# Values before projection steps in every unit of the attention ring of a decoder layer

## The chip, the core and the metric

The kernel runs on one core of a Trainium2 chip. Its engines have one instruction stream each: TensorE (PE in the profile, its weight loads PEld), VectorE (DVE), ScalarE (ACT), GpSimd (POOL) and SyncE (SP), which issues the DMAs. The metric is the device time of one execution in microseconds (us), lower is better; a comparison uses the median of several runs.

## What is computed

A pre-norm decoder layer on `x` of 4 x 1024 x 1024 (batch, tokens, width), in float32. The part that matters here is the first:

```python
x = x + attn(layernorm(x))     # 16 query heads, 2 key/value heads, head width 64, causal
# q, k, v = x wq.T + bq, x wk.T + bk, x wv.T + bv
# out = softmax(causal(q k.T / 8)) v ;  attn = out wo.T
x = x + fp8_product(layernorm(x), ctx)   # quantised to fp8 values
x = x + expert_choice_ffn(layernorm(x))  # 16 experts, top-k tokens of each
```

## The kernel before

Attention goes through 32 query tiles `t` of 128 tokens, `b, i = divmod(t, 8)`: `b` is the batch, `i` the tile in it, and causality gives tile `i` (i+1) x 128 keys. The heads of a tile are taken in 8 pairs `p`. A unit `g` is the step of the ring. In the four narrow tiles (`i < 4`) a unit is a pair of heads; in the four wide tiles (`i >= 4`) it is one head, so a pair has two units. That is 96 units a batch and 384 in all.

What one unit asks of each engine:

- TensorE, in `unit`: the scores of unit g+2 (`unit_scores`, lines 760 to 763); the transposes of the probabilities of unit g (`prob_transposes`, 791 or 795), which wait until VectorE has read the transposes of unit g-1 out of PSUM; the projection steps that `fill` gives to this place (731 to 733 for q and k, 747 to 749 for v, 828 to 830 for the output projection); and the values of unit g-1 (`values`, `head_values`, 803 to 805). Every product is three float16 matmuls, high and low parts.
- VectorE: row maxima (`row_max`, 1436 and 1439, or 1443) of unit g+2, the low parts of the transposed probabilities (`prob_low`, 1453 or 1459) of unit g, and once per pair a list of other work (`extras`): layer norm statistics, residuals of the output projection (1480), maxima of the context, and the low parts of q and k (1403, 1393).
- ScalarE: the exponentials (`exponentials`, 1070), the high parts of the transposed probabilities (`prob_high`, 1079 or 1084), the evacuation of a finished pair of values (`evacuate_o`, 1092), and at the end of a pair where a q or k group has ended its evacuation (`evacuate_qk`, 1041, then 1047 or 1053).

The projections of the coming tiles are split into groups of 8 steps (`tile_groups`), and each group has its pairs. All groups share one PSUM bank, `M_BANK`. A q group ends in pairs 1, 2 (tile i=0 and 1) or 1 and 7, a k group in pair 7 of tile 0 and pair 6 of tile 7. Tile 0 and the wide tiles of the last batch have units with no projection step: `fill` does nothing there.

The values of a pair lie in another single bank, `O_BANK`. Before the first values of a pair, TensorE waits until the pair before it is evacuated:

```python
if (i < NARROW or u % 2 == 0) and pair:
    pe.wait_ge(o_ready, pair)
```

`evacuate_o(pair)` signals `o_ready`. On ScalarE its place is fixed. In a narrow tile, iteration `p` is `evacuate_o(pair - 2)`, `exponentials(g + 1)`, `prob_high(g)`, and then `extras(p)`, whose last call is `evacuate_qk` for a group that ended in pair `p`. In a wide tile, with g the first unit of the pair, it is `exponentials(g + 1)`, `prob_high(g)`, `exponentials(g + 2)`, `evacuate_o(pair - 1)`, `prob_high(g + 1)`, `extras(p)`. `evacuate_qk` waits for the last matmul of its group (`qk_done`), and then runs one copy out of PSUM and two (q) or four (k) copies of 64 partitions.

All orders are written by hand; nothing is planned at run time. Each engine goes through its own list in order.

Of the kernel before, what the change touches and what calls it, by code (L numbers as in the profile page):

```python
# [70 lines left out]
def decoder_layer(nc, x, ctx_w, mask, wq, bq, wk, bk, wv, bv, wo, router_w, router_b, expert_w, expert_b, out):  # L71
# [9 lines left out]
    with ExitStack() as ctx:  # L81
# [342 lines left out]
        def unit_of(g):  # L424

            b, u = divmod(g, UNITS)
            if u < NARROW * PAIRS:
                return b * QT + u // PAIRS, u % PAIRS
            u -= NARROW * PAIRS
            return b * QT + NARROW + u // HEADS, u % HEADS  # L430

        def heads_at(g):

            t, u = unit_of(g)
            return t * HEADS + (2 * u + 2 if t % QT < NARROW else u + 1)

        def batch_end(g):

            return g % UNITS >= UNITS - 2 and g < B * UNITS - 2
# [255 lines left out]
        def _(pe):  # L695
# [32 lines left out]
            def qk_step(bank, half, cols, d):  # L728

                toks = slice(half * 512, half * 512 + 512)  # L730
                mm(bank, wT[:, 0, d, cols], xT[:, 0, d, toks], start=(d == 0), stop=False)  # L731
                mm(bank, wT[:, 0, d, cols], xT[:, 1, d, toks], start=False, stop=False)  # L732
                last = mm(bank, wT[:, 1, d, cols], xT[:, 0, d, toks], start=False, stop=(d == DT - 1))  # L733
                if d == DT - 1:
                    last.then_inc(qk_done, 1)
# [4 lines left out]
            def v_step(bank, half, s):  # L740

                cols = slice((HEADS + KV) * HD, (HEADS + 2 * KV) * HD)
                t = 4 * half + s // 2
                toks = slice(t * P, t * P + P)
                own = bank[:, s // 2 * P:s // 2 * P + P]
                for d in range(4 * (s % 2), 4 * (s % 2) + 4):
                    mm(own, xT[:, 0, d, toks], wT[:, 0, d, cols], start=(d == 0), stop=False, skip_group_check=True)
                    mm(own, xT[:, 0, d, toks], wT[:, 1, d, cols], start=False, stop=False, skip_group_check=True)
                    last = mm(own, xT[:, 1, d, toks], wT[:, 0, d, cols], start=False, stop=(d == DT - 1), skip_group_check=True)
                if s == 7:  # L750
                    last.then_inc(v_done, 1)
# [14 lines left out]
            def unit_scores(g):  # L766

                t, u = unit_of(g)
                b, i = divmod(t, QT)
                slot = g % 2  # L770
                if i == 0:
                    pe.wait_ge(q_lo, max(qk_n["k", b, 0], qk_n["q", b, 0, PAIRS - 1]) + 1)
                if i == NARROW:
                    pe.wait_ge(q_lo, max(qk_n["k", b, 1], qk_n["q", b, 1, u // 2]) + 1)
                if i < NARROW:
                    for j in range(2):
                        scores(i, u * 2 + j, j, 2 * slot + j)
                else:
                    scores(i, u, slot, 2 * slot)

            def prob_transposes(g):

                t, u = unit_of(g)
                i = t % QT
                for c in range(2):
                    if g:
                        pe.wait_ge(pT_lo, 2 * g - 1 + c)
                    if i < NARROW:
                        for k in range(i + 1):
                            own = prob[:, g % 2, 512 * c + k * P:512 * c + k * P + P]  # L790
                            last = nc.tensor.transpose(psT[:, 4 * c + k, :], own, id_f[:])
                    else:
                        keys, blocks = parts(i, c)
                        for n, k in enumerate(range(keys.start, keys.stop)):
                            last = nc.tensor.transpose(psT[:, blocks.start + n, :], prob[:, g % 2, k * P:(k + 1) * P], id_f[:])  # L795
                    last.then_inc(pT_done, 1)

            def head_values(i, j, own):

                o = ps[:, O_BANK, j * HD:(j + 1) * HD]  # L800
                vc = slice(j * HD, (j + 1) * HD)
                for t in range(i + 1):
                    mm(o, own(0, t), v_sb[:, t, 0, vc], start=(t == 0), stop=False)  # L803
                    mm(o, own(0, t), v_sb[:, t, 1, vc], start=False, stop=False)  # L804
                    last = mm(o, own(1, t), v_sb[:, t, 0, vc], start=False, stop=(t == i))  # L805
                last.then_inc(pv_done, 1)

            def values(g):

                t, u = unit_of(g)  # L810
                b, i = divmod(t, QT)
                if i in (0, NARROW) and u == 0:
                    pe.wait_ge(v_lo, v_n[b, 1 if i else 0] + 1)
                pair = t * PAIRS + (u if i < NARROW else u // 2)
                if (i < NARROW or u % 2 == 0) and pair:
                    pe.wait_ge(o_ready, pair)
                if i < NARROW:
                    for j in range(2):
                        head_values(i, j, lambda hl, k: pT[:, g % 2, hl, 4 * j + k, :])
                else:  # L820
                    head_values(i, u % 2, lambda hl, k: pT[:, g % 2, hl, k, :])

            def o_step(bank, w, half, d):

                cols = slice(half * 512, half * 512 + 512)
                if d % 4 == 0:
                    pe.wait_ge(oT_loaded, 64 * w + 32 + 8 * d)
                mm(bank, oT[:, 0, d, :], woT[:, 0, d, cols], start=(d == 0), stop=False)  # L828
                mm(bank, oT[:, 0, d, :], woT[:, 1, d, cols], start=False, stop=False)  # L829
                last = mm(bank, oT[:, 1, d, :], woT[:, 0, d, cols], start=False, stop=(d == DT - 1))  # L830
                if d == DT - 1:
                    last.then_inc(wo_done, 1)

            def bank_free(m):

                kind, n = groups[m][:2]
                if kind in "qk":
                    pe.wait_ge(qt_ready, n + 1)
                elif kind == "v":
                    pe.wait_ge(vt_ready, n + 1)  # L840
                else:
                    pe.wait_ge(x1_ready, n + 1)

            def fill(t, p, part, of):

                steps = share.get((t, p), [])
                for m, d in steps[part * len(steps) // of:(part + 1) * len(steps) // of]:
                    kind, n, b, half, arg = groups[m]
                    bank = ps[:, M_BANK, :]
                    if d == 0:  # L850
                        if m:
                            bank_free(m - 1)
                        if kind != "o" and b:
                            pe.wait_ge(xT_loaded, 32 * ((b - 1) * QT + (NARROW if half == 0 else QT)))
                    if kind == "q":
                        qk_step(bank, half, q_cols(arg), d)
                    elif kind == "k":
                        qk_step(bank, half, k_cols, d)
                    elif kind == "v":
                        v_step(bank, half, d)  # L860
                    else:
                        o_step(bank, t - 1, arg, d)

            def unit(g, p, part, of):

                t, u = unit_of(g)
                pe.wait_ge(prob_ready, heads_at(g))
                if g + 2 <= LAST and not batch_end(g):
                    unit_scores(g + 2)
                prob_transposes(g)  # L870
                if batch_end(g) and g % 2:
                    unit_scores(g + 1)
                    unit_scores(g + 2)
                fill(t, p, part, of)
                if g:
                    values(g - 1)

            def attention(t):
                g = first_unit(t)
                for p in range(PAIRS):  # L880
                    if t % QT < NARROW:
                        unit(g + p, p, 0, 1)
                    else:
                        for j in range(2):
                            unit(g + 2 * p + j, p, j, 2)
# [1029 lines left out]
```

## Time and profile before

| | |
|---|---|
| median of 3 runs | 2236.01 us (2235.6 to 2236.24) |
| the profiled execution, its own time | 2233.02 us |
| span of its instructions | 2231.2 us |
| mean granted TensorE clock | 0.978 of full speed |
| attention ring, in the span | from about 126 to 1696 us |
| busy in the whole span: PE, DVE, ACT | 93%, 82%, 59% |

The profile is one execution, and its own time is the one that a sum over its rows is compared with. The start and end of an instruction are in us from the first instruction. A matmul row's length is modelled and includes what overlaps the next one, so the rate of matmuls is read from their starts.

### The profile page before, as it was taken

What the parts mean: (1) busy time and instruction counts of PE and PEld (TensorE: products, weight loads), DVE (VectorE), ACT (ScalarE), POOL (GpSimd) and SP (SyncE); (2) the same over time, 40 slices, a digit from 0 to 9 for tenths busy, and PEclk for the clock granted to TensorE, in tenths of its full rate; (3) what the DMA queues carried; (4) which work ended last, traced back from release to release, by engine and by line L of the source; (5) the groups of instructions that cost most, each with busy time, mean ns of one, the idle gap of its engine ahead of it and who ended that gap; (6) DMA issues with size and microseconds to landing.
All of it is one profiled execution on the core that took longest, in us unless ns stands there. A gap on an engine that the chain in (4) does not pass through costs nothing.

```text
span 2231.2 us, 45986 instructions
## 1 busy us (share of the span) xinstructions
PE 2068.7 (93%) x18402; PEld 1276.5 (57%) x18402; DVE 1824.7 (82%) x3572; ACT 1322.6 (59%) x2866; POOL 422.4 (19%) x313
## 2 busy tenths in 40 slices
PE   4989999998999999889999999999995999999997
PEld 3545566665556666646666664666662455555543
DVE  7658989987788888778888866779997999994569
ACT  5456667766677777666777756677883444442111
POOL 0000000002323221133223112323130000002059
PEclk8989999999999999999999999999998999999999
DMA  7024443323432322224322212324315456530087
GB/s 294 1 71 109 114 109 89 91 74 71 116 81 63 86 55 61 77 62 119 82 63 77 62 49 62 81 67 153 87 44 172 146 181 200 152 112 35 1 294 272
DMA packets 212807, 230.68 MB, mean 103 GB/s; under 512 B 162032, under 2 KB 162160, under 8 KB 212592
## 3 DMA queue, kind: packets, MB, share of 16 engines
q1 hardware_dynamic: 212592, 227.73, 35.4%
q8 instruction: 145, 2.38, 0.4%
q14 instruction: 70, 0.57, 0.1%
HBM read 130.17 MB, written 59.77 MB: 85 GB/s over the span
## 4 chain that ended last, share of the span: by engine, by line
PE 43%; DVE 31%; ACT 9%; issue 7%; DMA 2%; SPq 1%; POOL 0%; DVEq 0%; ACTq 0%
DVE pT L1459 5%; PE ps L795 4%; DVE unread L1443 3%; PE ps L731 3%; PE ps L733 3%; PE ps L732 3%; PE ps L960 3%; PE ps L961 2%; PE ps L962 2%; PE ps L760 2%; PE ps L763 2%; PE ps L924 2%; ACT prob L1070 2%; DVE x2l L1812 2%; PE ps L828 2%
## 5 line engine op out<-in xcount | busy, mean ns | idle before, releaser
L1070 ACT ACTIVATE prob<-ps,ebias,sc 128x512 f32<-128x512 f32 (+7 forms) x512 | 424.9, 835 | 126.9 <-DVE unread L1443 104.1
L1459 DVE SCALAR_TENSOR_TENSOR pT<-ps,pT 128x384 f16<-128x384 f32 (+2 forms) x640 | 351.5, 591 | 72.0 <-ACT pT L1084 70.6
L1084 ACT ACTIVATE pT<-ps 128x384 f16<-128x384 f32 (+2 forms) x640 | 300.9, 525 | 84.6 <-PE ps L795 81.7
L1443 DVE TENSOR_SCALAR_CACHE_REDUCE unread<-ps,sc 128x640 fp8e4<-128x640 f32 (+3 forms) x256 | 275.0, 1074 | 53.9 <-PE ps L763 52.6
L760 PE MATMUL ps<-k_sb,q_sb 128*128 128x512 f16 (+3 forms) x768 | 251.2, 329 | 18.8 <-DVE k_sb L1393 8.6
L795 PE MATMUL ps<-id_f,prob 128*128 128x128 f32 x1664 | 234.6, 277 | 26.0 <-DVE pT L1459 24.7
L763 PE MATMUL ps<-k_sb,q_sb 128*128 128x512 f16 (+3 forms) x768 | 247.7, 328 | 0.0
L803 PE MATMUL ps<-v_sb,pT 128*128 128x64 f16 x2304 | 242.3, 193 | 5.7 <-ACT o_sb L1092 4.6
L804 PE MATMUL ps<-v_sb,pT 128*128 128x64 f16 x2304 | 242.5, 193 | 0.0
L805 PE MATMUL ps<-v_sb,pT 128*128 128x64 f16 x2304 | 242.5, 193 | 0.0
L803 PEld LDWEIGHTS ps<-v_sb,pT 128*128 128x128 f16 x2304 | 209.5, 98 | 51.1 <-ACT o_sb L1092 8.9
L804 PEld LDWEIGHTS ps<-v_sb,pT 128*128 128x128 f16 x2304 | 205.6, 98 | 40.9
L731 PE MATMUL ps<-xT,wT 128*128 128x512 f16 x576 | 222.3, 386 | 4.4 <-DVE wT L1331 3.8
L732 PE MATMUL ps<-xT,wT 128*128 128x512 f16 x576 | 221.8, 385 | 0.0
L733 PE MATMUL ps<-xT,wT 128*128 128x512 f16 x576 | 221.4, 384 | 0.0
L1092 ACT ACTIVATE o_sb<-ps,rinv 128x64 f32<-128x64 f32 x512 | 132.9, 314 | 143.7 <-PE ps L805 125.0
L795 PEld LDWEIGHTS ps<-id_f,prob 128*128 128x128 f32 x1664 | 185.0, 141 | 55.4 <-DVE pT L1459 41.8
L805 PEld LDWEIGHTS ps<-v_sb,pT 128*128 128x128 f16 x2304 | 205.9, 98 | 0.0
L828 PE MATMUL ps<-woT,oT 128*128 128x512 f16 x512 | 194.9, 381 | 6.4 <-ACT qt L1041 2.5
L829 PE MATMUL ps<-woT,oT 128*128 128x512 f16 x512 | 194.8, 380 | 0.0
L830 PE MATMUL ps<-woT,oT 128*128 128x512 f16 x512 | 194.7, 380 | 0.0
L962 PE MATMUL ps<-w_e,x3T 128*128 128x512 f16 x512 | 194.0, 379 | 0.0
(237 smaller groups left out, 4327.9 us busy)
## 6 DMA issues: line engine op xcount, KB each, us to landing
cx<-in_ctx_dram SPq DMA_DIRECT2D x64, 512.0 KB, 4.4
x<-in_x_dram SPq DMA_DIRECT2D x32, 512.0 KB, 3.7
x_dram<-x SPq DMA_DIRECT2D x32, 512.0 KB, 3.3
x1l<-x_dram SPq DMA_DIRECT2D x32, 512.0 KB, 3.3
x_dram<-x1l SPq DMA_DIRECT2D x29, 512.0 KB, 2.6
x2l<-x_dram SPq DMA_DIRECT2D x28, 512.0 KB, 5.3
out_dram<-x2l SPq DMA_DIRECT2D x28, 512.0 KB, 3.9
xa<-in_x_dram SPq DMA_DIRECT2D x24, 512.0 KB, 4.4
```

The source lines that it names most:

```text
L731: mm(bank, wT[:, 0, d, cols], xT[:, 0, d, toks], start=(d == 0), stop=False)
L732: mm(bank, wT[:, 0, d, cols], xT[:, 1, d, toks], start=False, stop=False)
L760: mm(bank, q, k_sb[:, j, 0, c:c + n], start=True, stop=False)
L763: last = mm(bank, q, k_sb[:, j, 1, c:c + n], start=False, stop=True)
L795: last = nc.tensor.transpose(psT[:, blocks.start + n, :], prob[:, g % 2, k * P:(k + 1) * P], id_f[:])
L803: mm(o, own(0, t), v_sb[:, t, 0, vc], start=(t == 0), stop=False)
L804: mm(o, own(0, t), v_sb[:, t, 1, vc], start=False, stop=False)
L805: last = mm(o, own(1, t), v_sb[:, t, 0, vc], start=False, stop=(t == i))
L1070: A(prob[:, slot, 512 * j:512 * j + width], src, ACT.Exp, scale=col(CEXP), bias=ebias[:, slot, j:j + 1], accum_out=rsum[:, h:h + 1]).then_ ...
L1084: A(pT[:, slot, 0, keys, :], psT[:, blocks, :], ACT.Copy, scale=P_SCALE).then_inc(pT_hi, 1)
L1443: V.tensor_scalar(unread[:, 0:(i + 1) * P], flat(src)[:, 0:(i + 1) * P], col(NEXP), LIMIT, ALU.mult, ALU.min, accum_out=ebias[:, slot, 0:1 ...
L1459: V.scalar_tensor_tensor(out=pT[:, slot, 1, keys, :], in0=psT[:, blocks, :], scalar=P_SCALE, in1=pT[:, slot, 0, keys, :], op0=ALU.mult, op ...
```

## The change

In `unit`, the values of the unit one place back are issued ahead of the projection steps of this unit. No instruction is added or removed, on any engine, and no wait is; ScalarE, VectorE, GpSimd and SyncE keep their lists as they are.

```diff
                 if batch_end(g) and g % 2:
                     unit_scores(g + 1)
                     unit_scores(g + 2)
-                fill(t, p, part, of)
                 if g:
                     values(g - 1)
+                fill(t, p, part, of)
```

## Rows read from the trace of the kernel before

**Rows 1.** The ring's stretch: busy us of PE, PEld, DVE, ACT, POOL; granted clock.
```profile
126.00:1696.00 1570.00, 1486.36 (x14984) 968.87 (x14984) 1303.51 (x2719) 1099.43 (x2573) 326.11 (x265) 0.99 0.32 84
```

**Rows 2.** Waits in the ring: who for whom, us in total, times, longest.
```profile
ACT o_sb L1092 <- PE ps L805: 125.0, 74, 4.3
...
ACT qt L1041 <- PE ps L733: 73.0, 52, 4.0
...
PEld ps L795 <- DVE pT L1459: 41.8, 96, 2.2
...
PEld ps L791 <- DVE pT L1453: 22.8, 23, 3.2
...
PEld ps L791 <- DVE pT L1459: 17.1, 27, 3.2
...
PEld ps L803 <- ACT o_sb L1092: 8.9, 13, 2.2
```

**Rows 3.** TensorE in order of time, tile 10 (i=2), units 1 and 2.
```profile
616.97 0.38 PE L733 MATMUL ps<-xT,wT 128*128 128x512 f16 x1
617.19 0.19 PE L803 MATMUL ps<-v_sb,pT 128*128 128x64 f16 x1
...
617.71 0.33 PE L760 MATMUL ps<-k_sb,q_sb 128*128 128x384 f16 x1
...
619.13 0.38 PE L828 MATMUL ps<-woT,oT 128*128 128x512 f16 x1
```

**Rows 4.** ScalarE in order of time behind the end of that q group.
```profile
617.39 0.78 ACT L1041 ACTIVATE qt<-ps,bqk,sc 128x512 f32<-128x512 f32 x1 [0.76 <-PE ps L733]
...
619.50 0.52 ACT L1092 ACTIVATE o_sb<-ps,rinv 128x64 f32<-128x64 f32 x2
```

**Rows 5.** ScalarE behind the end of a k group, tile 8 into tile 9.
```profile
566.46 0.78 ACT L1041 ACTIVATE qt<-ps,bqk,sc 128x512 f32<-128x512 f32 x1 [0.43 <-PE ps L733]
...
569.84 0.52 ACT L1092 ACTIVATE o_sb<-ps,rinv 128x64 f32<-128x64 f32 x2
```

**Rows 6.** TensorE in order of time, tile 0, units 2 and 3.
```profile
143.45 0.22 PE L760 MATMUL ps<-k_sb,q_sb 128*128 128x128 f16 x1
...
146.15 0.23 PE L803 MATMUL ps<-v_sb,pT 128*128 128x64 f16 x1 [1.98 <-ACT o_sb L1092]
```

**Rows 7.** Tile 9 (i=1), units 3 to 5: ScalarE, VectorE, TensorE.
```profile
584.32 0.78 ACT L1041 ACTIVATE qt<-ps,bqk,sc 128x512 f32<-128x512 f32 x1 [4.05 <-PE ps L733]
...
588.63 0.69 DVE L1453 SCALAR_TENSOR_TENSOR pT<-ps,pT 128x512 f16<-128x512 f32 x1 [2.23 <-ACT pT L1079]
...
594.17 0.65 PE L791 MATMUL ps<-id_f,prob 128*128 128x128 f32 x4 [0.65 <-DVE pT L1453]
```

**Rows 8.** Tile 13 (i=5), unit 3: ScalarE, and TensorE behind its transposes.
```profile
753.66 0.51 ACT L1092 ACTIVATE o_sb<-ps,rinv 128x64 f32<-128x64 f32 x2
...
754.01 0.38 PE L731 MATMUL ps<-xT,wT 128*128 128x512 f16 x1
```

**Rows 9.** TensorE in tile 28 (i=4), its last unit.
```profile
1535.11 0.20 PE L803 MATMUL ps<-v_sb,pT 128*128 128x64 f16 x1 [0.29 <-ACT o_sb L1092]
```

**Rows 10.** Tile 13, a q group's end and two units on: ScalarE, VectorE, TensorE.
```profile
755.51 0.78 ACT L1041 ACTIVATE qt<-ps,bqk,sc 128x512 f32<-128x512 f32 x1 [0.58 <-PE ps L733]
...
759.11 1.02 DVE L1459 SCALAR_TENSOR_TENSOR pT<-ps,pT 128x384 f16<-128x384 f32 x2 [0.67 <-ACT pT L1084]
...
759.72 0.55 PE L795 MATMUL ps<-id_f,prob 128*128 128x128 f32 x3
```

**Rows 11.** Four short stretches, columns as in the first group.
```profile
548.00:552.00 4.00, 1.94 (x19) 1.06 (x17) 3.89 (x7) 1.92 (x6) 3.84 (x3) 1.00 0.00 0
552.00:556.00 4.00, 3.78 (x11) 1.43 (x11) 3.89 (x11) 1.55 (x4) 1.60 (x1) 0.57 0.00 0
208.00:212.00 4.00, 1.85 (x23) 1.21 (x21) 3.23 (x7) 1.92 (x6) 0.00 (x0) 1.00 0.83 293
212.00:216.00 4.00, 4.00 (x38) 2.33 (x37) 3.86 (x11) 2.06 (x5) 0.00 (x0) 1.00 0.21 86
```

## The prediction

> **What bounds the kernel now.** I read the page first, then the ring by itself, its waits, and a few units in order of time. In the ring TensorE is busy for 1486 of 1570 us, ScalarE for 1099 [rows 1]. So work only moved on TensorE can win back no more than the 84 us in which TensorE is idle there, and any new wait on TensorE is paid nearly in full. The waits say where the idle time is: mostly ahead of the transposes, which wait for VectorE to free their banks: 39.9 us in the narrow tiles (line 791) and 41.8 us in the wide ones (line 795). For the evacuation of `O_BANK` the values wait hardly at all, 8.9 us in 13 places, while ScalarE waits 125 us for the values, and 73 us for the ends of q and k groups [rows 2]. In today's order the projection steps stand between the transposes and the values; they are what gives ScalarE time to free `O_BANK`.
>
> **The change part by part.** No instruction comes or goes and the DMA queues keep their order, so engine work costs nothing. The seams on TensorE are only permuted: a projection matmul is followed by the next work 0.22 us after its start whether that is values (616.97 to 617.19) or scores. Between two transposes of successive units lies the same work as before. What changes is who waits.
>
> *1. Values behind a group's end, narrow tiles.* In a narrow tile ScalarE's list runs: evacuate the q or k group that ended in unit g-1, then `evacuate_o` of pair g-2, then the rest. The values in unit g need that `evacuate_o`. Before, TensorE had scores, transposes and 2.6 us of projection steps (12 x 0.22) ahead of them; now only scores and transposes. The sum, from rows of tile 10: ScalarE begins the q evacuation 0.42 us after the start of the group's last matmul (616.97 to 617.39), and its `evacuate_o` ends 2.63 us later (617.39 to 619.50 + 0.52) [rows 3, 4]. That is 3.05 us after the last matmul. TensorE gets to the values after 0.22 us and scores plus transposes, 1.42 us at i=2 (617.71 to 619.13), so it waits 3.05 - 0.22 - 1.42 = 1.41 us. At i=0 scores plus transposes take some 0.6 (143.45 to 146.15 is 2.70, less 1.98 of idle time and the last transposes' overlap) [rows 6]: a wait of 2.2. For i=1 and 3 I take even steps: 1.0 and 1.85, waits of 1.83 and 0.98. Unit 0 of tile i=4 (one head, estimated 1.2) waits 1.6. A k group takes 3.90 us to the end of `evacuate_o` (566.46 to 570.36) [rows 5], so 4.10 - 1.0 = 3.10.
>
> This price is not only argued: tile 0 has no projection step in unit 3, so there the values already follow the transposes behind a q group's end, and they wait 1.98 us [rows 6].
>
> Per batch `tile_groups` gives nine such ends: 2 x 2.2 (tile i=0), 3.10 (its k, felt in tile 1), 2 x 1.83, 1.41, 2 x 0.98 (felt at the first and third unit of tile 3), 1.6: 16.2 us. Four batches make 65, less 2 us that stand in tile 0 and about 1 in the first unit of tile 28, which has no projection step either: 62 us gross.
>
> Not all of it lasts, because some transposes behind such an end wait already, and a TensorE that is late waits less there. I followed tile 9 behind its second q group (ScalarE's copy out of PSUM at 584.32): VectorE's low part comes at 588.63, and the transposes of unit 5 at 594.17, held by VectorE [rows 7]. That is 9.85 us after the copy. In the new order TensorE alone would need 2.7 to the values, then values, projection steps, scores and transposes, values, steps, scores: about 10.2. So the 1.83 us shrink to 0.35, and 0.3 for the group's later end. Where nothing waits now, as in tile 10, the whole amount stays. Bounds: 62 if none is absorbed, 22 if all of the 39.9 us are. I take 34, a little over half.
>
> *2. Values in the wide tiles.* There `evacuate_o` of the last pair stands behind an exponential of the next. In tile 13 it ends at 754.17, while the transposes leave TensorE free for values at 754.01 [rows 8]: 0.16 us of waiting, and where the order is already so, in the last unit of tile 28, 0.29 are measured [rows 9]. With 0.22 for each pair with projection steps in tiles i=4 to 6 (72 in three batches, 18 in the last): 20 us. At i=7 the longer unit should cover it; bounds 0 and 30 x 0.29 = 9, I take 0.
>
> *3. Group ends come later by one stretch of values*, 0.52 us (617.19 to 617.71) [rows 3]. ScalarE already waits for them in most cases. Behind the q group of tile 13 ScalarE's wait of 0.58 ends in a low part that begins at 759.11; its first half (0.55) ends just ahead of the transposes at 759.72 [rows 10]. No slack, so 0.5 for each of 18 such ends: 9 us; residuals and batch ends, bounds 0 and 12, taken as 6.
>
> Parts 2 and 3 are 35 us gross against 41.8 us of waits of the wide transposes; none absorbed is 35, all is 0; I take half, 18.
>
> *4. The clock.* After a stretch with TensorE busy for 1.94 of 4 us the next 4 us have a granted clock of 0.57, that is, mostly 1.2 instead of 2.4 GHz; after an equal one (1.85 of 4) it stays 1.00 [rows 11]. One such fall costs 4 x 0.43 = 1.7 us of matmul time. Some 15 new waits (i=0: 7, k: 4, the second one at i=1: 4) are near 2 us or longer. With one fall for two waits: 13 us, of which I take 8, as a late TensorE wins some back; bounds 0 and 15 x 1.7 = 25. The Trainium skill, "TensorE: Matmul & The Clock Gate", section "HAM oscillation — how this bites in real kernels", says that a wait which comes back every iteration throttles the clock again each time. By that rule part 4 would be 25; the second pair of stretches doesn't show it.
>
> **Sum.** 34 + 18 + 8 = 60 us. The profiled execution took 2233.0 us (its span 2231.2 and 1.8 around it): 2293. The median is 3.0 above it: 2236 + 60, so 2296.
>
> **Rivals.**
> *Faster.* ScalarE no longer waits 125 us for values: it runs `evacuate_o` as soon as it gets there, is early for the next exponential and high part, VectorE follows, and the transposes' 81.7 us of waits melt. For it: the 125 us are ScalarE's largest wait. Against it: its list then makes it wait for the next transposes instead, and behind group ends it goes from the evacuation to `evacuate_o` without a pause for the values [rows 4, 5]. It decides if the waits won exceed those lost; with half of the 81.7 won and the smallest loss of part 1 (22): 2236 - 41 + 22 = 2217. Chance 0.06.
> *The change doesn't do what it says.* `o_ready` is there in time at nearly all ends, because ScalarE runs its list earlier when it isn't held up by values. For it: those 125 us again. Against it: the place where the order is already so [rows 6]. Then nothing is lost or won: 2236. Chance 0.05.
> *Hidden as far as can be.* VectorE sets the pace, and every wait of the transposes takes up a new one: 62 - 39.9 = 22 of part 1, none of parts 2 and 3, no fall of the clock: 2258. For it: tile 9. Against it: VectorE is busy for 1303 of 1570 us [rows 1], so it isn't the bound everywhere. Chance 0.10.
> *Nothing absorbed, the clock falls each time.* 62 + 35 + 25 = 122: 2358. For it: tile 10, where no wait follows. Against it: tile 9. Chance 0.09 for more than 2345.
> *The clock falls behind each of the 15 longer waits*, with the rest as forecast: 15 x 1.7 = 25, so 34 + 18 + 25 = 77: 2313. For it: one of the two pairs in [rows 11], against it the other. Chance 0.15, part of the forecast's. It is the rule of the Trainium skill that part 4 names.
>
> **How the numbers follow.** The forecast, with that last case, has 0.70: 2262 to 2345. Its lower end is part 1's 22 with a few us of the others, its upper one 62 + 18 + 25. With the hidden case the range is 2250 to 2345 and holds 0.80; the faster case, no change and the largest loss stay outside. A measurement of this kernel tells about 0.2% (4.5 us) from no change: faster by more 0.06, within it 0.05, slower 0.89.
>
> **What the profile of the changed kernel would show.** Right: the weight loads of line 803 wait for ScalarE's line 1092 for 60 to 100 us instead of 8.9, in bursts of 1 to 3 us in narrow tiles just behind group ends; ScalarE's 125 us at line 1092 nearly gone; its waits for group ends up by some 20 us; the transposes' 81.7 us down by a third to a half; more stretches at a lower clock near tiles i=0 and 1. Time between 126 and 1696 us grows, the rest doesn't. Wrong: line 803 waits no longer than before, so the evacuation comes earlier than its list suggests; or it waits as priced and the transposes give all of it back.

## Result and profile after

The changed kernel takes 2308.05 us (median of 4 runs, 2307.24 to 2312.78) where the kernel before takes 2235.81 on the same chip (2234.74 to 2236.24): a ratio of 1.0327, 95% interval 1.0314 to 1.0339, or 72 us more. The forecast was 2296 with a range of 2250 to 2345. The profiled execution took 2312.78 us with a span of 2311.0.

The ring of the changed kernel, as in [rows 1]:

```profile
126.00:1774.00 1648.00, 1510.29 (x14984) 969.63 (x14984) 1300.24 (x2719) 1103.54 (x2573) 325.61 (x265) 0.98 0.31 80
```

It is 78 us longer than before, and the whole span is 80 us longer, so nearly all of the loss is here. The number of matmuls is the same. TensorE is idle for 137.7 us instead of 83.6: 54 of the 78. The other 24 are time in which it is busy for longer with the same work, most of it at a lower clock (below).

Waits in the ring of the changed kernel, as in [rows 2]:

```profile
ACT qt L1041 <- PE ps L733: 128.6, 62, 4.5
...
PEld ps L803 <- ACT o_sb L1092: 95.4, 106, 3.3
...
PE ps L803 <- ACT o_sb L1092: 68.0, 60, 3.1
DVE x L1480 <- PE ps L830: 56.1, 42, 8.2
...
PEld ps L795 <- DVE pT L1459: 43.9, 85, 2.3
...
PEld ps L791 <- DVE pT L1459: 14.2, 24, 2.9
PEld ps L791 <- DVE pT L1453: 11.0, 8, 3.3
...
ACT o_sb L1092 <- PE ps L805: 2.3, 3, 1.8
```

Three things are to be seen. The weight loads of the values (line 803) now wait 95.4 us for `evacuate_o`, against 8.9; that is the new wait (as idle time of the matmuls themselves it is 68.0 us in 60 places, against 4.6). ScalarE's 125 us of waits for values have shrunk to 2.3, but it has gained nothing by that: it now waits 128.6 us for the ends of q and k groups, against 73, and VectorE 56.1 us, against 28.8, for those of the output projection (line 1480). And the transposes (791 and 795) still wait 69.1 us, against 81.7.

One such place in order of time, tile 10, behind the same q group as in [rows 3, 4]. ScalarE:

```profile
649.05 0.78 ACT L1041 ACTIVATE qt<-ps,bqk,sc 128x512 f32<-128x512 f32 x1 [2.57 <-PE ps L733]
649.86 1.27 ACT L1047 ACTIVATE q_sb<-qt 64x512 f16<-64x512 f32 x2
651.15 0.52 ACT L1092 ACTIVATE o_sb<-ps,rinv 128x64 f32<-128x64 f32 x2
```

TensorE, the values that wait for it:

```profile
651.73 0.20 PE L803 MATMUL ps<-v_sb,pT 128*128 128x64 f16 x1 [1.30 <-ACT o_sb L1092]
```

ScalarE first stands idle for 2.57 us (before: 0.76). The group ends later in the unit, by the 0.52 us of the values, and ScalarE is there sooner, as it no longer waits for values (1.77 us in this iteration before). Then it works through the group and the evacuation, and now TensorE stands idle for 1.30 us. The two engines wait for each other in turn.

The clock. Four-microsecond stretches of the changed kernel in tiles 8 and 9; the columns are those of [rows 1], the granted clock is third from the end:

```profile
561.00:565.00 4.00, 1.84 (x19) 1.01 (x17) 1.86 (x6) 3.65 (x10) 0.00 (x0) 1.00 0.33 66
565.00:569.00 4.00, 4.00 (x21) 1.77 (x19) 3.76 (x11) 0.00 (x0) 1.20 (x3) 1.00 0.00 0
569.00:573.00 4.00, 1.85 (x20) 1.14 (x19) 0.65 (x2) 3.74 (x11) 3.60 (x5) 1.00 0.00 0
573.00:577.00 4.00, 4.00 (x22) 1.95 (x21) 2.94 (x8) 1.25 (x6) 3.92 (x2) 0.57 0.02 4
...
593.00:597.00 4.00, 1.22 (x12) 0.87 (x9) 0.92 (x2) 3.64 (x7) 0.00 (x0) 1.00 1.17 291
597.00:601.00 4.00, 3.78 (x16) 1.63 (x17) 2.13 (x4) 3.87 (x13) 0.00 (x0) 0.57 0.05 19
```

TensorE waits for `evacuate_o` in the first, third and fifth of these stretches, 2.15, 2.15 and 3.00 us. Behind two of them the granted clock is 0.57, so mostly 1.2 GHz instead of 2.4; behind the first, where it was busy for as long as in the third, it stays at 2.4. Over the whole execution the mean granted clock is 0.969 against 0.978. What the lower clock can take away is span x (1 - clock): 2311.0 x 0.031 = 71.6 us against 2231.2 x 0.022 = 49.1, so about 22 us more (some 2 us of it uncertain by rounding; 18 to 22 over the four runs). By the clock's record in the trace the lower level holds in the ring for 82 us instead of 44, which takes away 41 us instead of 22. So 19 of the 22 us lie in the ring; the rest lies behind it, where the code is the same.

### The profile page after: what moved, and what is told of

Same layout as the page of the kernel before. It is cut to its first block and busy times, and to the rows that moved or that the text cites. A ratio compares the mean times of both kernels' runs of the same rounds, so it can differ in the third digit from the quotient of the medians.

```text
span 2311.0 us, 45986 instructions
## 1 busy us (share of the span) xinstructions
PE 2094.6 (91%) x18402; PEld 1278.7 (55%) x18402; DVE 1821.5 (79%) x3572; ACT 1326.7 (57%) x2866; POOL 421.8 (18%) x313
## 5 line engine op out<-in xcount | busy, mean ns | idle before, releaser
L803 PE MATMUL ps<-v_sb,pT 128*128 128x64 f16 x2304 | 246.7, 195 | 72.2 <-ACT o_sb L1092 68.0
L803 PEld LDWEIGHTS ps<-v_sb,pT 128*128 128x128 f16 x2304 | 208.9, 99 | 99.2 <-ACT o_sb L1092 95.4
L805 PE MATMUL ps<-v_sb,pT 128*128 128x64 f16 x2304 | 245.8, 194 | 0.0
L804 PE MATMUL ps<-v_sb,pT 128*128 128x64 f16 x2304 | 245.8, 194 | 0.0
L731 PE MATMUL ps<-xT,wT 128*128 128x512 f16 x576 | 225.7, 392 | 3.8 <-DVE wT L1331 3.8
L732 PE MATMUL ps<-xT,wT 128*128 128x512 f16 x576 | 225.1, 391 | 0.0
L733 PE MATMUL ps<-xT,wT 128*128 128x512 f16 x576 | 224.6, 390 | 0.0
L960 PE MATMUL ps<-w_e,x3T 128*128 128x512 f16 x512 | 194.3, 379 | 0.0
L962 PE MATMUL ps<-w_e,x3T 128*128 128x512 f16 x512 | 194.2, 379 | 0.0
```

The lines of the kernel that those rows point to most:

```text
L960: mm(bank, hi, w_e[:, 0, d, cols], start=(d == 0), stop=False)
L962: last = mm(bank, lo, w_e[:, 0, d, cols], start=False, stop=(d == DT - 1))
```

## Experiments

The first account, theory A, is the forecast's: the values wait for `O_BANK`, behind group ends above all. The rivals are B, that the groups' later ends cost by themselves, and C, that TensorE's order costs as such. The letters are set out anew in each later expectation. Differences are medians against the kernel before on the same chip in the same series (2235.18, then 2233.89, then 2236.65).

**1 and 2. The order changed in part of the units.** Values first only in the 36 units behind a narrow q or k end (the diff), or in all but these (`first` is then `not behind_group_end(g)`); ScalarE as before.

```diff
+                first = behind_group_end(g)
+                if g and first:
+                    values(g - 1)
                 fill(t, p, part, of)
-                if g:
+                if g and not first:
                     values(g - 1)
```

Only behind narrow ends. Expected:

> Values first in 36 units only: those behind the end of a q or k group in a narrow tile. Theory A (the values wait for O_BANK, whose evacuation stands behind the group's evacuation on ScalarE): the waits of the weight loads of line 803 for line 1092 are about 68 us, and the time is 2236 + 50, some 2286 (2275 to 2300). Theory B (the loss comes from groups that end later, behind the values, so that ScalarE and VectorE are late): few of the 36 units hold a group's end themselves, so some 2240. Theory C (the order on TensorE costs by itself, in weight loads or clock): 36 of 384 units, some 2243.

Measured: 2256.96 us, 1.0106 (1.0085 to 1.0126), +22.

All but behind narrow ends. Expected:

> Values first in all units but those 36. Theory A: only the shorter waits of the wide tiles are left, some 25 us at line 803, and the time is 2236 + 20, some 2256 (2245 to 2268). Theory B: nearly all group ends are still late, so near 2300. Theory C: 348 of 384 units, near 2301.

Measured: 2268.6 us, 1.0151 (1.0134 to 1.0168), +33.

Every theory missed: the first is 18 us below A's window, the second 0.6 us above it, which is within the noise. The weight loads' waits for the evacuation are 58.5 and 37.7 us. These two kernels also do something that none of the theories had thought of: where a steps-first unit is followed by a values-first one, only scores and transposes lie between two stretches of values. They are no clean halves, and only the next ones, which leave TensorE's order alone, tell A from B.

**3 and 4. The changed kernel, with ScalarE evacuating earlier.** Narrow tiles first, then wide ones too.

```diff
-                        if pair >= 2 and (i or p):
-                            evacuate_o(pair - 2)
...
                         prob_high(g0 + p)
+                        if pair:
+                            evacuate_o(pair - 1)
...
-                        if i == NARROW and p == 0:
-                            evacuate_o(pair - 2)
```

And in the second kernel, for the wide tiles, also:

```diff
+                        evacuate_o(pair - 1)
                         if p < PAIRS - 1 or i < QT - 1:
                             exponentials(g + 2)
-                        evacuate_o(pair - 1)
```

Narrow tiles. Expected:

> The changed order, and on ScalarE in narrow tiles the evacuation of the pair before stands right behind prob_high, ahead of the group's evacuation. Theory A: the waits at line 803 fall from 95 to about 25 us and the time by some 50, to about 2258 (2245 to 2270). Theory B: the groups end where they do and are evacuated even later, so 2308 or more. Theory C: 2308.

Measured: 2256.83 us, 1.0102 (1.0086 to 1.0118), +22.

Narrow and wide tiles. Expected:

> As the run before, and in wide tiles too the evacuation stands ahead of the second exponential. Theory A: no wait at line 803 is left to speak of (under 6 us), and the time is 15 to 20 us below the run before, about 2240 (2225 to 2255); what is left over the kernel before is the price of later group ends. Theory B: 2308 or more. Theory C: 2308.

Measured: 2248.47 us, 1.0051 (1.003 to 1.0072), +13. TensorE's order is that of the changed kernel in both, and they take back 51 and 59 of its 72 us. A hit the first (2258 expected). The second lies in A's window (2225 to 2255), 8 us above its figure, and 8 instead of 15 to 20 us below the first. C falls, and B could at most explain the 13 that remain.

**5 and 6. What the remaining 13 us are.** The kernel of experiment 4 with the steps first again in the 132 units in which a group ends; and a control, ScalarE's early list with the old order everywhere.

```diff
+                ending = t * PAIRS + p in ends and part == of - 1
-                if g:
+                if g and not ending:
                     values(g - 1)
                 fill(t, p, part, of)
+                if g and ending:
+                    values(g - 1)
```

Expected of the first:

> The early ScalarE list of the experiment before it, and the projection steps come first again in the 132 units in which a group ends; in all other units the values stay first. That list left some 13 us over the kernel before (2248). Theory A (what is left is the price of group ends that come one stretch of values later): nearly all of it goes, 2235 to 2240, and ScalarE's waits for q and k groups (89 us there) return to about 73. Theory B (what is left is the early list itself, which makes ScalarE wait for the reciprocals, 121 us): no change, about 2248. Theory C (TensorE's order costs by itself): a third of the units changed back, so a third of 13: about 2244.

Measured: 2249.38 us, 1.0065 (1.0052 to 1.0079), +15.

Expected of the control:

> The control: TensorE in the order of the kernel before (projection steps first everywhere), ScalarE with the early evacuation in narrow and wide tiles. Theory A: nothing in that order waits for the evacuation (4.6 us), so the early list can win nothing: 2232 to 2240, and ScalarE's 125 us of waits for the values stay about where they were. Theory B: the early list costs some 13 us in either order: about 2248. If the list is faster in either order (a rival to the account that it only takes back the new waits), it would be below 2228.

Measured: 2252.55 us, 1.0086 (1.0069 to 1.0102), +19. Theory B of this pair is right about both times: nothing came back in the first kernel, so the remaining 13 us are not the price of late group ends, and the early list by itself costs 19 in the old order. What it costs there can be read from the control's waits in the ring:

```profile
ACT o_sb L1092 <- PE ps L805: 299.0, 182, 5.3
...
ACT qt L1041 <- PE ps L733: 12.6, 19, 1.7
...
PE ps L731 <- ACT qt L1041: 8.0, 11, 1.8
...
PE ps L828 <- ACT qt L1041: 5.9, 9, 1.9
```

ScalarE now waits 299 us for values (before 125) and comes late to the groups, for which it hardly waits; so TensorE waits 13.9 us until the bank of the groups is free (8.0 and 5.9; before, 2.5). In the kernel of experiment 4 this wait is missing, and ScalarE waits for VectorE's reciprocals instead (120.8 us, against 46.2 in the changed kernel). That its 13 us are the list's price too is therefore likely, but not shown. The two orders and the two lists make a square: old list, +0 and +72; early list, +19 and +13. With `O_BANK` free in time the order of TensorE adds nothing to the time, and may even win a few us.

**7 and 8. Where on TensorE the price arises.** ScalarE's old list; values first only in the 132 units in which a group ends, and the counterpart, in all but those (the diff of experiment 5, with `ending` and `not ending` exchanged for the first).

Only where a group ends. Expected:

> ScalarE's list as in the kernel before, and the values first in the 132 units alone in which a group ends. This makes the group ends late by a stretch of values (0.5 us) and little else: the unit behind a narrow group end keeps its projection steps first. Theory A: 63 of these ends are q and k groups for which ScalarE waits, at 0.2 to 0.3 us each 13 to 19 us: 2248 to 2254. Theory B (late ends are hidden by ScalarE's slack): 2236 to 2240. Theory C (order itself, 132 of 384 units of a cost of 72): 2260.

Measured: 2283.1 us, 1.0219 (1.0193 to 1.0246), +49.

All but where a group ends. Expected:

> The changed kernel with ScalarE's list as it was, but the projection steps first in the 132 units in which a group ends. Theory A: each of the 36 waits behind narrow q and k ends shrinks by the 0.5 us by which the group ends earlier (18 us) and the price of late ends (13 us) goes: about 2277, line 803 waiting for some 60 us in PE's and 75 us in the weight loads' rows. Theory B (only the waits for the evacuation cost, late ends are free): the waits shrink alone: about 2290. Theory C (order itself, two thirds of the units left): 2284, with line 803 as long as in the changed kernel.

Measured: 2244.08 us, 1.0051 (1.0034 to 1.0069), +10. All theories missed both. Putting the steps first again in these 132 units takes away 62 of the 72 us. But these two kernels, and those of experiments 9 and 10, also have places where a values-first unit follows a steps-first one, with only scores and transposes between the values; they are no clean halves either. The waits of the second kernel, from an execution of 2251.34 us, 7 above the median:

```profile
ACT qt L1044 <- PE ps L733: 88.5, 55, 4.7
...
PEld ps L803 <- ACT o_sb L1095: 57.6, 71, 3.2
...
PEld ps L795 <- DVE pT L1462: 34.0, 67, 2.3
...
PEld ps L791 <- DVE pT L1462: 14.0, 24, 2.7
...
PEld ps L791 <- DVE pT L1456: 8.0, 7, 3.2
```

The weight loads of the values still wait 57.6 us, 49 more than before. But ScalarE waits 40 us less for groups than in the changed kernel (88.5), the transposes wait only 56.0, 26 less than before, and TensorE's idle time in the ring is 96 us, 12 more than before, where the changed kernel has 54 more. The clock takes away 32 us in this ring, 10 more than before, where the changed kernel has 19 more. What a kernel pays does not follow from the sum of its waits for the evacuation: in the profiled executions 49 us of new ones went with 18 us of loss here, 50 with 25 in experiment 1 and 29 with 36 in experiment 2. In the first kernel the weight loads wait 36.2 us for the evacuation, ScalarE 117.1 us for groups and the transposes 92.2, more than before. Its profiled execution was the fastest of six (2274.34 us), with a mean clock of 0.979; the other five have 0.973 to 0.976. How its 49 us divide among these stays open.

**9 and 10. Which group ends.** As experiment 8, but with the steps first only where a q or k group ends (63 units, evacuated by ScalarE), or only where an output-projection or v group does (69 units, VectorE's).

```diff
-                ending = t * PAIRS + p in ends and part == of - 1
+                ending = t * PAIRS + p in ends and part == of - 1 and groups[ends[t * PAIRS + p]][0] in "qk"
```

q and k. Expected:

> The changed kernel, with the projection steps first in the 63 units alone in which a q or k group ends (ScalarE evacuates these groups); the 69 units in which an output-projection or v group ends (VectorE takes those) keep the values first. With steps first in all 132 the kernel took 2244, so these units carry 62 of the change's 72 us. Theory D1 (only ScalarE's groups matter, since the evacuation of the values stands behind them in its list): nearly all 62 come back, 2246 to 2252. Theory D2 (a group that ends late costs the same whoever takes it, 62/132 = 0.47 us each): 63 x 0.47 = 30, so 2278. Theory A (only the waits for the evacuation behind the 36 narrow q and k ends, each shorter by 0.5): 2290.

Measured: 2260.37 us, 1.0107 (1.0091 to 1.0123), +24.

Output projection and v. Expected:

> The counterpart: the changed kernel with the projection steps first in the 69 units alone in which an output-projection or v group ends. Theory D1: next to nothing, 2300 to 2308. Theory D2: 69 x 0.47 = 32, so 2276. Theory A: 2308.

Measured: 2292.91 us, 1.0266 (1.0249 to 1.0283), +56. So 48 us come back at the 63 ends that ScalarE takes and 16 at the 69 others, 0.77 and 0.23 us each, and the two add up to 64, close to the 62 of both. That lies between D1 and D2, nearer to D1. With the q and k ends early again, ScalarE's wait for them is 89.9 us; with the others early it stays at 129.0, as in the changed kernel.

**11. Only the long waits taken away.** The changed kernel; ScalarE evacuates the pair of values ahead of the group instead of behind it, only in the 36 narrow iterations in which a q or k group ends.

```diff
+            def ahead(pair):
+                return pair // PAIRS % QT < NARROW and pair in ends and groups[ends[pair]][0] in "qk"
...
-                        if pair >= 2 and (i or p):
+                        if pair >= 2 and (i or p) and not ahead(pair - 1):
                             evacuate_o(pair - 2)
...
                         prob_high(g0 + p)
+                        if ahead(pair):
+                            evacuate_o(pair - 1)
...
-                        if i == NARROW and p == 0:
+                        if i == NARROW and p == 0 and not ahead(pair - 1):
                             evacuate_o(pair - 2)
```

Expected:

> The changed kernel; ScalarE's list is changed only in the 36 narrow iterations in which a q or k group ends: there the pair of values before is evacuated ahead of the group instead of behind it. TensorE's order stays, so the groups end as late as in the changed kernel; only the long waits for O_BANK behind them go. Theory A (these waits are the price): the 51 us that the early narrow list won, without what that list costs by itself: 2242 to 2257. Theory D (the late ends themselves are the price, through ScalarE's wait for them, 129 us here): the waits of line 803 go, but at least half of the price stays, 2270 to 2285, with ScalarE still waiting over 110 us for the groups.

Measured: 2263.14 us, 1.0121 (1.0108 to 1.0135), +26. Its waits:

```profile
ACT qt L1041 <- PE ps L733: 91.8, 59, 3.4
...
PEld ps L803 <- ACT o_sb L1092: 27.9, 75, 3.3
```

With the groups ending as late in their units as in the changed kernel, 46 of the 72 us are gone, together with 67.5 us of the weight loads' waits. The time misses both windows, 6 us above A's and 7 below D's. ScalarE's wait for the groups, which D wanted above 110 us, falls from 128.6 to 91.8, as fits a TensorE that is held up less. So the waits behind narrow q and k ends are the larger part of the price; experiment 9 had pointed to q and k ends from TensorE's side. What the moved evacuation costs by itself is not known.

**12. Groups that end still earlier.** From the kernel before: in the 132 units in which a group ends, the steps come even ahead of the transposes.

```diff
+                ending = t * PAIRS + p in ends and part == of - 1
+                if ending:
+                    fill(t, p, part, of)
                 prob_transposes(g)
...
-                fill(t, p, part, of)
+                if not ending:
+                    fill(t, p, part, of)
```

Expected:

> The other direction, from the kernel before: in the 132 units in which a group ends the projection steps come ahead even of the transposes, so each group ends earlier by the transposes. If time follows the lateness of the group ends alone, 132 x 0.47 x (transposes 0.3 to 0.6 against 0.5 to 0.7 of values) gives up to 40 us: 2195 to 2225. If an order without slack is what costs (the rival: transposes later by some 2.6 us of steps are late for ScalarE and VectorE, and the next transposes then follow after scores and values alone), it is slower: 2250 to 2300.

Measured: 2280.25 us, 1.0201 (1.0187 to 1.0215), +44, in the rival's range. Two of its waits:

```profile
ACT pT L1088 <- PE ps L795: 103.2, 100, 3.2
ACT pT L1083 <- PE ps L791: 102.9, 40, 7.4
```

ScalarE waits 102.9 us for the narrow transposes, against 9.0 us in the kernel before, up to 7.4 us at once. TensorE itself now waits 36 us until the bank of the groups is free (2.5 before). So an early group end is no gain in itself, and the order before is better than its neighbours on both sides. None of the twelve kernels beats the one before. A second bank for the values, which would take the wait away without touching a list, wasn't tried: the ring's code uses banks 0 to 7 already.

## Why the prediction came out as it did

**The mechanism and the narrow waits: right.** The values' weight loads were to wait 60 to 100 us (95.4), in bursts behind narrow group ends (experiment 11: 67.5 of them go with those 36 places). The single waits are close too, by the idle time ahead of the first values: 1.30 us in tile 10 where 1.41 was worked out, 3.00 behind the k group of tile 8 where it was 3.10.

```profile
597.22 0.24 PE L803 MATMUL ps<-v_sb,pT 128*128 128x64 f16 x1 [3.00 <-ACT o_sb L1092]
```

TensorE's idle time in the ring tells what came of this in sum. Experiment 11 keeps TensorE's order and takes away the 36 long waits:

| idle time of TensorE in the ring, us | before | changed | experiment 11 |
|---|---|---|---|
| at the values (803), for `evacuate_o` | 4.6 | 68.0 | 8.7 |
| at the transposes (791, 795), for VectorE | 53.5 | 47.5 | 61.8 |
| at the scores (760), for ScalarE's exponentials | 6.5 | 4.5 | 11.4 |
| all | 83.6 | 137.7 | 100.5 |

The last column is from these lines:

```profile
PE ps L795 <- DVE pT L1465: 30.4, 48, 2.1
PE ps L791 <- DVE pT L1459: 18.9, 20, 3.1
...
PE ps L791 <- DVE pT L1465: 12.5, 9, 3.1
PE ps L760 <- ACT prob L1070: 11.4, 15, 2.4
PE ps L803 <- ACT o_sb L1092: 8.7, 29, 3.0
```

**Part 1, net 34 us: near.** Experiment 11 gives 46 us for those waits and their share of the clock. Of this the clock (0.975 over a span of 2261.3 is 56.5 us, against 71.6) is some 15, which leaves about 31; by the table it is 37. What the moved evacuation costs by itself isn't known and would be on top. Of 59 us of idle time at the 36 places (62 were priced) 22 were given back (28 were forecast).

**Parts 2 and 3, net 18 us: right in sum, by luck.** Experiment 11 leaves 26 us, of which some 7 are clock (56.5 against 49.1), so about 19, and 17 by the table, with the same reservation. But its terms are others. The wide values were priced at 20 us of idle time; in experiment 3, where only their waits are left, the weight loads wait 23.3 us, 0.5 at most, but TensorE idles for only 5.3. And the transposes, which were to swallow half of both parts, wait 8 us longer instead, and the scores 5. Freeing `O_BANK` in narrow and wide tiles takes back all but 13 us, and with the early list the order at group ends is worth nothing (2249.38 against 2248.47). Under the old list late ends go with longer waits for the bank (95.4 us against 57.6 in experiment 8); whether they cost something apart from that stays open, and the +49 of the first kernel of that pair speaks for it.

**Part 4, the clock: the step that failed by size.** Taken as 8 us, measured as about 22 in the profiled execution (18 to 22 over four runs), 19 of them in the ring. That execution took 80 us more than the one before, 20 more than the forecast's 60; the clock's 14 are most of this. It lies near the upper bound, 15 x 1.7 = 25. The Trainium skill, "TensorE: Matmul & The Clock Gate", section "HAM oscillation — how this bites in real kernels", tells of a wait of some 3 to 5 us for a DMA, in each iteration, that throttles the clock each time. Carried over to the shorter waits here (3.1 us at most), that gives the 25. In size the trace is nearer to that than to my 8, though not each wait brought a fall, as the stretch from 561 us shows. (The upper end of the forecast adds up to 2341, not to the 2345 that it states; the measured time is below both.)

**Absorption at the transposes: one effect was left out.** Their waits were to fall by a third to a half of 81.7 us; they fell by 12.6. By the table the late values did take up 14 us of TensorE's idle time at the transposes and 7 at the scores, but the new order by itself had first made both longer. Tile 9, on which I had built this, went on TensorE as reckoned. The same place as in [rows 7], ScalarE's copy of the q group, VectorE, and the transposes of units 4 and 5:

```profile
614.12 0.78 ACT L1041 ACTIVATE qt<-ps,bqk,sc 128x512 f32<-128x512 f32 x1 [4.22 <-PE ps L733]
```

```profile
618.42 0.69 DVE L1453 SCALAR_TENSOR_TENSOR pT<-ps,pT 128x512 f16<-128x512 f32 x1 [2.65 <-ACT pT L1079]
619.15 3.45 DVE L1403 TENSOR_TENSOR q_sb<-qt,q_sb 64x512 f16<-64x512 f32 x2
...
624.74 0.68 DVE L1453 SCALAR_TENSOR_TENSOR pT<-ps,pT 128x512 f16<-128x512 f32 x1
```

```profile
616.80 0.20 PE L803 MATMUL ps<-v_sb,pT 128*128 128x64 f16 x1 [1.73 <-ACT o_sb L1092]
620.30 0.60 PE L791 MATMUL ps<-id_f,prob 128*128 128x128 f32 x4
625.48 0.66 PE L791 MATMUL ps<-id_f,prob 128*128 128x128 f32 x4 [1.09 <-DVE pT L1453]
```

VectorE's first low part comes 4.30 us after the copy, as before (4.31). But the transposes of unit 5 come 11.36 us after it, not 9.85, and they still wait for VectorE (1.09 us, before 0.65). Without this wait TensorE would be there 10.27 us after the copy, close to the 10.2 of the forecast, and 0.42 of the 1.73 us would be left. What came on top is VectorE's, which is busy without a pause between its two low parts: the two subtractions at line 1403 take 3.45 us, where they took 1.39 before.

```profile
589.35 1.39 DVE L1403 TENSOR_TENSOR q_sb<-qt,q_sb 64x512 f16<-64x512 f32 x2
```

The second one in the changed kernel took 2.75 us (the median at this line is 0.69). It began while a product on GpSimd ran (line 1857, from 619.40 us, 2.64 us long) and ended 0.54 us behind it. The four others at this line that took over 1 us, two in either kernel, also overlap a TENSOR_TENSOR of GpSimd. That these hold VectorE up is likely, but no run moved GpSimd's work. So the 1.51 us that were left two units on are not the late values' alone.

**ScalarE's waits for group ends: up by 56 us, not 20.** ScalarE no longer loses time to the values and is at its group's place in the list sooner, and the group ends later in the unit: in tile 10 it waits 2.57 us instead of 0.76.

**The rivals.** The faster case fell by its own point of decision: of the 125 us won at line 1092, 56 turned up again at line 1041 and 30 as waits for VectorE's reciprocals (46.2 against 16.5), and the transposes' waits hardly melted. That nothing would change, or all be hidden (2258), fell with the 54 us of new idle time. The case in which the clock falls behind every longer wait (2313) was nearest to the time, with 5 us too much.

## What to carry to other kernels

Before moving work between a wait and its release, write down what the releasing engine must do between the two; where its list holds a rare long item (here 2.6 us for a q group and the evacuation behind it, 3.9 for a k group), the moved work was the cover, and the cheapest remedy is in that list, only at the rare places (46 of 72 us came back so, where the early list everywhere cost 19 by itself). When you say that a late engine will catch up at a later wait, ask also what the new order does to that wait by itself, and read the list of the engine that ends it: in tile 9 one long instruction of VectorE undid most of what was caught up. And the sum of the new waits is not the price: 50 us of them went with 25 us of loss in one kernel and 29 with 36 in another (experiments 1 and 2). TensorE's idle time and the clock have to be read beside it.

## What was not expected of the hardware

60 waits of TensorE for one buffer, none over 3.1 us and 68 us in all in a ring of 1.6 ms, went with a mean granted clock that fell from 0.978 to 0.969: some 22 us, about a quarter of the profiled loss. Not each wait lowered it: of two of 2.15 us in tile 8 the one that ends at 563.63 us was followed by no fall, the one that ends at 571.87 by one. Nor does their sum tell the price: 63 us of new idle time at the values went with 19 us of clock in the changed kernel's ring, 62 with 10 in the kernel of experiment 10, and 35 with 10 in that of experiment 8.
